# First mixture of experts: GpSimd adds a tile's rows to memory five tiles behind its gather instead of six

## What was changed

GpSimd's turn s still issues gather s first. Behind it, it now issues the add of tile s - 5 instead of s - 6, from turn 5 on instead of turn 6, and the loop has one turn less. All waits and buffers are the same.

```diff
-        for s in range(NT + 6):
+        for s in range(NT + 5):
             if s < NT:
                 if s > 2:
                     e.wait_ge(S.pe_xt, s - 2)
                     e.wait_ge(S.gat, s - 2)
                 e.indirect_dma_start(XI[(s + 2) % 3], None, D.XN, bass.IndirectOffsetOnAxis(IDX[:, s:s + 1], 0)).then_inc(K.gathered[(s + 2) % 3], 16)
-            if s > 5:
-                add_rows(s - 6)
+            if s > 4:
+                add_rows(s - 5)
```

## The program it belongs to

```python
for e in range(E):
    y = _swiglu(normed, gate_up_w[e], down_w[e])
    out = out + comb[:, e, None] * y          # comb is zero but for a row's two chosen experts
out = out + _swiglu(normed, shared_gate_up_w, shared_down_w)
x = _layernorm(x + out)
```

## Baseline

| quantity | value |
|---|---|
| time, median of 3 runs | 2281.64 us (2281.39 to 2285.62) |
| the profiled execution's own time | 2280.26 us |
| its span | 2278.5 us |
| mean granted TensorE clock | 0.967 |
| busy: TensorE / VectorE / ScalarE / GpSimd | 92% / 77% / 59% / 28% |
| gathers (line 1009) | 71, 71.1 us busy on GpSimd |
| adds (line 1002) | 71, 112.7 us busy on GpSimd |
| scaled rows (line 1374) on the chain that ended last | 2% |

### One profiled run, no edit

One profiled execution on the slowest core, in us unless ns is written; L12 is line 12 of the kernel. 1 busy time (PEld: TensorE's weight loads), 2 busy tenths in 40 slices (PEclk: granted clock), 3 DMA queues, 4 the chain that ended last, 5 costly groups with the idle time before them and its releaser, 6 DMA issues.

```text
span 2278.5 us, 49239 instructions
## 1 busy us (share of the span) xinstructions
PE 2104.8 (92%) x18242; PEld 1301.3 (57%) x18242; DVE 1764.1 (77%) x3083; ACT 1335.4 (59%) x2557; POOL 637.7 (28%) x761
## 2 busy tenths in 40 slices
PE   7999999879999999985876999999999999999998
PEld 5888886556666666654653333344434434448886
DVE  4777767656666666657989899989989998946878
ACT  6787785214544444443331899888888898862110
POOL 1000000103333333333553333533443343322000
PEclk9999999999999999997886999999999999998999
DMA  5445445752222222223333010101101010200000
GB/s 183 155 138 170 142 139 208 199 194 60 39 56 38 37 38 39 38 34 140 133 137 137 31 59 31 43 30 51 40 34 51 35 40 30 72 20 10 19 19 28
DMA packets 93350, 176.48 MB, mean 77 GB/s; under 512 B 16592, under 2 KB 64720, under 8 KB 91456
## 3 DMA queue, kind: packets, MB, share of 16 engines
q1 hardware_dynamic: 79488, 154.57, 19.9%
q0 software_dynamic: 13632, 18.77, 5.2%
HBM read 105.99 MB, written 66.78 MB: 76 GB/s over the span
## 4 chain that ended last, share of the span: by engine, by line
PE 44%; DVE 24%; issue 4%; ACT 4%; DMA 2%; POOL 1%; SPq 1%; DVEq 0%; POOLq 0%; ACTq 0%
PE PS L2369 11%; DVE NM L2250 7%; PE PS L2451 6%; PE PS L2394 5%; PE PS L58 4%; PE PS L60 4%; PE PS L59 4%; DVE HB L1365 3%; DVE HMX L1316 3%; PE PS L1537 2%; DVE TT L1731 2%; PE PS L2389 2%; DVE YIB L1374 2%; PE PS L2322 1%; DVE X L2641 1%
## 5 line engine op out<-in xcount | busy, mean ns | idle before, releaser
L2250 DVE TENSOR_REDUCE NM<-PS 128x2 f32<-128x1024 f32 (+3 forms) x608 | 678.8, 1161 | 60.1 <-PE PS L2394 55.9
L2155 ACT ACTIVATE E<-PS 128x512 f32<-128x512 f32 (+2 forms) x1280 | 634.4, 554 | 114.9 <-PE PS L2451 105.8
L2369 PE MATMUL PS<-E,VP 128*32 128x256 f32 (+1 forms) x5120 | 364.6, 370 | 1.5 <-ACT OT L2187 1.1
L2087 POOL TENSOR_SCALAR_AFFINE_SELECT E<-E 128x512 f32<-128x512 f32 x256 | 162.6, 637 | 290.5 <-ACT E L2155 290.5
L2369 PEld LDWEIGHTS PS<-E,VP 128*32 128x32 f32 x5120 | 110.1, 109 | 147.8 <-issue 110.3
L2451 PE MATMUL PS<-QK 50*128 50x512 f16 (+3 forms) x1152 | 185.0, 332 | 4.2 <-DVE X L2274 2.1
L58 PE MATMUL PS<-WALL,XIH 128*128 x426 | 162.0, 380 | 23.7 <-DVE YIB L1374 19.0
L2394 PE MATMUL PS<-QK 48*128 48x512 f16 (+3 forms) x1152 | 172.8, 338 | 7.4 <-DVE NM L2250 7.4
L1115 ACT ACTIVATE HB<-HB,SCH 128x768 f32<-128x768 f32 x71 | 66.5, 936 | 179.0 <-DVE SCH L1324 179.0
L1009 POOL DMA_INDIRECT XB<-x_normed,IDX x71 | 71.1, 1001 | 350.1 <-DVE GAT L1301 287.1
L59 PE MATMUL PS<-WALL,XIH 128*128 x426 | 161.5, 379 | 0.0
(11 more groups left out here) (367 smaller groups left out, 4420.8 us busy)
## 6 DMA issues: line engine op xcount, KB each, us to landing
WIN<-in_we SPq DMA_DIRECT2D x24, 768.0 KB, 4.8
parts<-PP SPq DMA_DIRECT2D x32, 512.0 KB, 3.0
WALL<-pairs_of_weights SPq DMA_DIRECT2D x8, 1536.0 KB
QK<-parts SPq DMA_DIRECT2D x96, 128.0 KB
pairs_of_weights<-WPH SPq DMA_DIRECT2D x24, 384.0 KB, 2.3
pairs_of_weights<-WIN SPq DMA_DIRECT2D x24, 384.0 KB, 3.1
WALL<-pairs_of_weights SPq DMA_DIRECT2D x8, 768.0 KB
QK<-parts SPq DMA_DIRECT2D x96, 64.0 KB
```

The source lines that it names most:

```text
L2087: e.affine_select(out=E[:, m % NE, :, 0:128], in_=E[:, m % NE, :, 0:128], pattern=[[0, 4], [1, 128]], compare_op=ALU.is_ge, fill=0.0, base ...
L2155: e.activation(dst, src, ACT.Exp, scale=unit).then_inc(S.ex, 1)
L2250: e.tensor_reduce(dst, src, AX, ALU.max).then_inc(S.mx, 1)
L2369: a = e.matmul(PS[32 * jj:32 * jj + 32, 7, 512 - n + c0:512 - n + c1], VP[b % 2][:, kt, 17 * hd:17 * hd + 32], E[:, m % NE, jj, c0:c1], st ...
```

## A guess before measuring

The prediction took the first mixture's closed tile loop through TensorE and VectorE's line 1374 as the bound. It took 3.2 us of waits from 2281.64 us, giving 2278.4 us, range 2275.8 to 2282.0.

## Measured

About level: a run takes 0.19% less time than it did.

| | before | after |
|---|---|---|
| time, median of 15 runs each, us | 2281.64 (2278.09 to 2285.62) | 2277.27 (2273.71 to 2281.27) |
| ratio | | 0.9981, 95% interval 0.9973 to 0.9989 |
| the profiled execution's own time / span, us | 2280.26 / 2278.5 | 2278.42 / 2276.7 |
| first start of line 1374, us into the span | 521.34 | 521.38 |
| first load of the next stage (line 1606), us into the span | 1024.36 | 1020.82 |

The change saves 4.3 us by the ratio (0.0019 of 2281.64; 2.5 to 6.2 us by its interval). In the two profiled executions the stage of the first mixture is 503.02 - 499.44 = 3.6 us shorter.

A forecast was written before the change was run, and what follows sets the result against it.

The forecast's parts named there:

- Line 1374 is on the loop, so its waits count in full: First mixture's closed tile loop: whatever delays line 1374 delays TensorE, which waits for it in 67 of 71 tiles, 19.0 us.
- The landing just fits into a round: Before the change, the same round's add lands after a median of 3.8 us; line 1374 starts 0.4 us later.
- Afterwards each landing has a whole round more: After the change, the add in that place of the round belongs to the next tile, giving each landing one round more.
- The four waits, 3.2 us, are the gain: VectorE's four waits for the add at line 1374 go: -3.2 us, all on the loop.
- Slow landings, up to 5.5 us, are why line 1374 waited: At line 1374: the slowest add landing took 5.5 us, which would be 1.3 us late; VectorE waited four times.
- The sum: Whole kernel: 2281.64 us less the profile's four waits at line 1374, 3.2 us, gives 2278.4 us.
- Nothing is gained at the stage's end: Last turns of the first mixture: the last two adds hang on the rows themselves, so no gain there.
- The way to end slower: adds meeting other transfers: Earlier adds meet weight loads or a gather, land 1.7 us later, hold GpSimd back: 2285 us; chance of over 0.2% slower 0.05.

## Review

### Why the prediction was right

The main cause: before the change, VectorE's scaling of a tile's rows (line 1374) waited for an add to memory that GpSimd issues in the same round of the tile loop (7.13 us), and that add landed only about 0.3 us ahead of the moment at which it was wanted. In four rounds it came later than that and stopped the loop; the change gives each add one round more. VectorE's waits for the add (3.2 us, four times) went to none, TensorE's wait for line 1374 fell from 19.0 to 15.5 us, and the stage became 3.6 us shorter, inside the measured gain of 2.5 to 6.2 us. With the old order and only a third buffer for the scaled rows, which takes off the same wait in another way, the kernel took 2277.63 us; the change takes 2277.27 us.

- *Line 1374 is on the loop, so its waits count in full.* Right. With three memsets that made each add start 0.81 us later in the kernel before, line 1374 waited 37.2 us in all, and the kernel became some 37 us slower (2321.02 us).
- *The landing just fits into a round.* Right, with the slack somewhat too large. The second loop, through GpSimd, is: from the start of line 1374 to the end of VectorE's step that picks a tile's gate weights (line 1301) 0.86 us, to the gather 0.76, to the add 1.29, the landing 3.8, and 0.15 until line 1374 starts; 6.86 us, beside a round of 7.13. So the slack was about 0.27 us and not 0.4. With the add 0.81 us later this gives 7.67 us, and the round shown of that kernel took 7.66; the 0.15 is read from that same round, so the two agree in part by construction. The median of all its rounds, 7.68 us, is the better sign.
- *Afterwards each landing has a whole round more.* Right: with the same 0.81 us put into the changed kernel it took 2277.51 us, and no wait for an add was left.
- *The four waits, 3.2 us, are the gain.* The mechanism was right, the size a little low: the stage gained 3.6 us in the profiles and 4.3 us in the time. Of the 3.6, TensorE's wait accounts for 3.5.
- *Slow landings, up to 5.5 us, are why line 1374 waited.* This holds for two of the four waits only. The 5.5 us belong to an add at the stage's end (issued at 995.84 us), behind which line 1374 did not wait. The waits of 1.20 and 1.11 us followed landings of 5.1 and 5.2 us; before those of 0.76 and 0.17 us the landings took 4.0 and 3.7 us, but GpSimd had started its gather 0.9 us late, or its add 0.6 us late. The sum did not need to know which, since the change gives slack to both.
- *The sum takes one profile's waits for every execution's.* That it came this near was in part luck. In the profiled execution with a third buffer and GpSimd's old turns, four adds landed after 4.6 to 5.7 us, and one gather and one add again started 0.9 and 0.6 us late. With two buffers and 0.27 us of slack these would have been waits of some 5 us, an estimate, instead of 3.2; the 4.3 us measured lie between the two.
- *Nothing is gained at the stage's end.* Right: the last add starts 5.3 us after the next-to-last rows begin to be scaled, now as before 5.2 us (1011.60 to 1016.87, 1015.26 to 1020.43).
- *The way to end slower: adds meeting other transfers.* It did not come. The landings took 3.7/3.8/5.0 us (smallest, median, largest of the 35 that the profile tells) against 3.6/3.8/5.5. The two gathers that the profile puts down to an add's landing (at 651.52 and 915.03 us) started some 0.75 us behind the end of line 1301, as the others do.

Issuing is the smaller part of an add's time: of 3.8 us from issue to landing GpSimd is busy for 1.59, and some 2.2 pass after that. For the add issued at 746.78 us the DMA engines are busy until about 750.3, and the landing follows some 0.4 us later. The Trainium skill, page "DMA: Bandwidth & Descriptors", section "Anatomy of one DMA — SWDGE (gpsimd) path", puts most of a DMA's fixed cost of about 2 us into the confirmation that the last byte has landed, not into issuing it. The trace agrees on the issuing; but here most of the 2.2 us goes by while the DMA engines are still busy, and only some 0.4 us behind that.

### What to carry to other kernels

Where a buffer is handed round between engines, draw the loop through it and add up its durations, landings of DMAs too: an engine that is idle for 4 of 7 us can still set the pace, if its loop is as long as the round. A loop that is shorter by only 0.3 us shows as a few odd waits in a profile and is worth that little, but it sets the pace as soon as more is added to it than was spare (0.81 us on GpSimd cost 37 us). One round more between a DMA and the reuse of its buffer, by an earlier issue or by one buffer more, takes the loop off the path; both gave the same time here.

### What was not expected of the hardware

Not every late add was a slow DMA. For two of the four waits the timeline of the kernel before shows GpSimd itself starting late:

```profile
796.30 1.00 POOL L1009 DMA_INDIRECT XB<-x_normed,IDX  x1 [5.17 <-issue]
...
801.68 0.54 DVE L1374 TENSOR_SCALAR YIB<-PS,GAT,RCH 128x256 f32<-128x256 f32 x1 [0.76 <-DMA x_resid<-YIB,IDX]
...
912.03 1.59 POOL L1002 DMA_INDIRECT x_resid<-YIB,IDX  x1 [0.88 <-issue]
...
915.90 0.54 DVE L1374 TENSOR_SCALAR YIB<-PS,GAT,RCH 128x256 f32<-128x256 f32 x1 [0.17 <-DMA x_resid<-YIB,IDX]
```

In most other rounds GpSimd is idle for some 4.24 us before the gather and for 0.30 us before the add. What held it up is not shown. The changed kernel has such late starts too (a gather 1.3 us late at 909.23 us, an add 0.6 us late at 532.01), and no wait of line 1374 follows.

The other two waits followed slow landings. At the longest one, in both kernels, the DMA view of the window from 645 to 652 us has a hardware queue that moves 1.05 MB beside the add. Kernel before:

```profile
q1 hardware_dynamic: 144, 1.05, 45.8%
q0 software_dynamic: 192, 0.26, 16.8%
```

This is a table that the kernel loads for the next stage (line 983, issued at 644.91), and the add issued at 646.06 landed after 5.1 us. So it looks as if a load that none of the tiles needs reached TensorE by way of a late add. That the load is the cause is not shown. Beside the same load the add took 5.0 us in the changed kernel, 4.9 with the third buffer and 5.1 with the change and the memsets; but in the kernel before with the memsets, the add issued 1.94 us behind the load landed after 3.9 us, though with the change and the memsets the distance was the same 1.95 us. And the landing of 5.2 us, behind the wait of 1.11 us, has no such load in its window (917 to 924 us); there, by the DMA view, the rows had been moved some 3.4 us after the issue, as in other rounds, and only the landing came late. Its cause stays open.
